# Expert units of a fused model: down products placed between the gate and the up products

**Trace summary.** How to read it: one execution, slowest core, us unless ns; L and a number is a source line. 1 busy time by engine, 2 the same in 40 slices (tenths; PEclk the granted TensorE clock), 3 DMA queues, 4 the chain that set the end, 5 groups by cost and what they waited for, 6 DMA issues and landing times.

```text
span 555.2 us, 6729 instructions; the slowest of 8 cores (547.5 to 555.2 us)
## 1 busy us (share of the span) xinstructions
PE 491.4 (88%) x2064; PEld 323.9 (58%) x2064; DVE 412.1 (74%) x612; ACT 257.3 (46%) x426; POOL 348.1 (63%) x327
## 2 busy tenths in 40 slices
PE   3767767999999999694999999998999979988796
PEld 2535433655556564243776777776776557656575
DVE  0489997798888988666589868676666788887434
ACT  0233533434425442213544556554556634435996
POOL 3149855999999999930346675868584636564100
PEclk8799888999999999997799999999999999999899
DMA  8701000101101000000000000000000000000001
GB/s 210 254 27 38 9 30 1 38 1 39 38 1 38 0 1 18 21 0 1 0 1 1 1 1 2 1 1 0 2 2 0 1 1 2 0 1 2 0 1 38
DMA packets 3074, 11.42 MB, mean 21 GB/s; under 512 B 416, under 2 KB 1008, under 8 KB 2784
## 3 DMA queue, kind: packets, MB, share of 16 engines
q1 hardware_dynamic: 2448, 9.84, 5.6%
q10 hardware_dynamic: 288, 0.66, 0.5%
q0 software_dynamic: 304, 0.50, 0.4%
HBM read 10.47 MB, written 0.52 MB: 20 GB/s over the span
## 4 chain that ended last, share of the span: by engine, by line
PE 62%; DVE 20%; issue 6%; ACT 5%; POOL 3%; DMA 3%; DVEq 0%; ACTq 0%; POOLq 0%
PE bank L1188 10%; PE bank L1347 8%; PE bank L1349 7%; PE bank L1348 7%; PE bank L1209 6%; DMA shape_c<-in_shape_c 3%; PE bank L1378 2%; PE bank L1114 2%; PE bank L1099 2%; DVE work L1922 2%; DVE work L1914 2%; PE bank L1270 1%; PE bank L1557 1%; PE bank L1249 1%; DVE work L1629 1%
## 5 line engine op out<-in xcount | busy, mean ns | idle before, releaser
L641 POOL TENSOR_TENSOR h_lo<-work,h_hi 128x512 fp32r<-128x512 f32 x81 | 105.7, 1308 | 112.6 <-ACT h_hi L877 103.1
L962 ACT ACTIVATE work<-bank,vec 128x512 f32<-128x512 f32 x81 | 55.7, 687 | 84.8 <-PE bank L1349 81.5
L1914 DVE SCALAR_TENSOR_TENSOR work<-bank,vec,work 128x512 f32<-128x512 f32 x72 | 54.0, 750 | 35.5 <-ACT work L962 28.0
L1347 PE MATMUL bank<-t_hi,w_lo 128*128 128x512 f32 x162 | 78.5, 485 | 0.0
L526 POOL TENSOR_TENSOR work<-work 128x1024 f32<-128x1024 f32 x23 | 61.4, 2688 | 15.9 <-ACT work L709 9.5
L1349 PE MATMUL bank<-t_hi,w_hi 128*128 128x512 f32 x162 | 65.4, 404 | 0.0
L1348 PE MATMUL bank<-t_lo,w_hi 128*128 128x512 f32 x162 | 65.3, 403 | 0.0
L1922 DVE TENSOR_TENSOR work<-work,bank 128x512 f32<-128x512 f32 x72 | 49.5, 687 | 16.0 <-PE bank L1378 13.0
L877 ACT ACTIVATE h_hi<-work 128x512 fp32r<-128x512 f32 x81 | 50.6, 625 | 19.2 <-DVE work L1922 12.7
L526 POOL TENSOR_TENSOR x<-work 128x1024 f32<-128x1024 f32 x26 | 51.7, 1988 | 1.4 <-POOL b_part L550 0.3
L1696 DVE TENSOR_TENSOR work<-bank,work 128x512 f32<-128x512 f32 x36 | 24.3, 688 | 18.3 <-PE bank L1188 11.9
(11 more groups left out here) (326 smaller groups left out, 1088.7 us busy)
## 6 DMA issues: line engine op xcount, KB each, us to landing
xT<-in_keys_x SPq DMA_DIRECT2D x8, 512.0 KB, 3.5
x<-in_token_x SPq DMA_DIRECT2D x1, 1792.0 KB, 24.5
x<-in_w_moe SPq DMA_DIRECT2D x1, 1728.0 KB, 19.6
x<-in_token_x SPq DMA_DIRECT2D x1, 512.0 KB, 11.5
tern_w<-in_tern_w SPq DMA_DIRECT2D x1, 512.0 KB, 3.3
out<-work SPq DMA_DIRECT2D x4, 128.0 KB, 1.9
w_l<-in_w_l SPq DMA_DIRECT2D x1, 458.0 KB, 24.3
shape_c<-in_shape_c ACTq DMA_DIRECT2D x1, 384.0 KB, 14.8
```

Source lines behind the costliest of these rows:

```text
L641: pl.tensor_tensor(h_lo[v % DEEP][:], hid[v % DEEP], h_hi[v % DEEP][:].bitcast(F32), ALU.subtract).then_inc(s("h_lo_done"), 1)
L962: a.activation(silu[v % DEEP], bank[:, v % 2, :], ACT.Silu, bias=vcol("b1", u) if u < PAIRS else vcol("sb1")).then_inc(s("silu_done"), 1)
L1347: mm(to, w_lo[:, blk, :], hi, start=start, stop=False)
L1914: v_.scalar_tensor_tensor(upb[v % DEEP], bank[:, 2 + v % 2, :], vcol("b3", u), silu[v % DEEP], ALU.add, ALU.mult).then_inc(s("up_done"), 1)
```

**Starting point.**

| what | value |
|---|---|
| time, median of 3 runs | 553.88 us (553.54 to 554.25) |
| profiled execution: its own time | 557.04 us |
| span of its slowest core, core 0 | 555.2 us (cores 547.5 to 555.2) |
| granted TensorE clock of core 0, mean | 0.956 |
| busy share, core 0 | PE 88%, DVE 74%, POOL 63%, ACT 46% |
| chain that ended last | PE 62%, DVE 20%, issue 6%, ACT 5%, POOL 3% |

**Reference program.**

```python
    x = _layernorm(x + _L0_attn_ref(x, W_qkv, W_out))
    # _L0_ffn_ref: 16 experts of 64 hidden features, top 2, and one shared expert of 128
    for e in range(E):
        h = jax.nn.silu(xf @ w1[e].T + b1[e]) * (xf @ w3[e].T + b3[e])
        y = y + gatew[:, e:e + 1] * (h @ w2[e].T + b2[e])
    hs = jax.nn.silu(xf @ sw1.T + sb1) * (xf @ sw3.T + sb3)
    y = y + hs @ sw2.T + sb2
    # then layernorm, _L1_attn_ref (conv, SSM scan, MLP), layernorm, _L1_ffn_ref (ternary), layernorm
```

**Modification.** The function that issued the gate and the up product of a unit is cut in two. Between the two the down product of unit v - 3 is issued, for units 3 to 80; the last three down products stay where they were. The first down product, ahead of `project(NF - 1)` now, waits for the last read of bank 6.

```diff
-            def experts_up(v):
+            def experts_gate(v):
                 t, u = divmod(v, UNITS)
                 k = t % 2
                 if u == 0:
...
                 ge(pe, s("silu_done"), v - 1)
                 three(bank[:, v % 2, :], GATE_B + u, t_hi[k][:], t_lo[k][:], True, True).then_inc(s("gate_ps"), 1)
+
+            def experts_up(v):
+                t, u = divmod(v, UNITS)
+                k = t % 2
                 ge(pe, s("up_done"), v - 1)
                 three(bank[:, 2 + v % 2, :], UP_B + u, t_hi[k][:], t_lo[k][:], True, True).then_inc(s("updone_ps"), 1)
...
                 if u == 0:
                     ge(pe, s("moe_done"), t - 1)
+                    if t == 0:
+                        pe.wait_ge(s("xoT_sb"), NF)
...
             for v in range(END):
                 if v < UNITS * NF:
+                    experts_gate(v)
+                    if LAG <= v < UNITS * NF:
+                        experts_down(v - LAG)
                     experts_up(v)
...
                 if v == 12:
                     router(NF - 1)
-                if v >= LAG:
+                if v >= UNITS * NF:
                     experts_down(v - LAG)
                 if v < UNITS * NF:
                     spread_gates(v)
```

**Outcome.** Change in run time: +1.1%.

The changed kernel took 558.91, 559.07 and 562.95 us in three runs; in a fourth, of 602.39 us, the cores of one die had a lower granted clock and took longer, and it isn't used. Beside 553.78 us for the kernel before (median of four runs on the same chip) the ratio is 1.011 (95% interval 1.0072 to 1.0148): slower by 1.1%, some 6 us. The forecast was 555.6 us, at most 557.8.

The account below looks back on a forecast made before the run. The prediction took TensorE to bound most of the expert units. To the 553.78 us before it added about 1.8 us of longer gate-spread waits, giving 555.6 us, range 552.8 to 557.8 us.

Parts of the forecast that it names:

- TensorE bounds the stretch, and only its waits for VectorE can change: 81 expert units: TensorE matmuls run without a gap, except 5.4 and 3.4 us idle in six gate-spread waits, all for VectorE.
- After a wait at the spread, VectorE's two products start 0.5 us later: Expert units after a spread wait: first product moves from 489.94 to near 490.45 us, second from 490.78 to near 491.28.
- These 0.5 us are added to the six waits that the trace of before shows, 1.8 us in all: TensorE's gate-spread waits: at most 6 x 0.5 = 3.0 us added; 3 to 4 of them taken, about +1.8 us.
- The down product puts the up products back by 0.7 us: Each changed expert unit: three down matmuls go ahead of the up products, which end about 0.7 us later.
- Waits of the down product ahead of the up products add little: Down products' waits for their operands, now ahead of the up products, were expected to add little; no size given.
- The way in which it could have ended faster: VectorE's 12.8 us between products frees side work, cutting a third of TensorE's 8.8 us waits: 551.0 us; faster, chance 0.18.

**Why the kernel got slower, and by more than forecast.**

The main cause of the measured 1.1% is that VectorE gets each unit's up products later, and that TensorE then waits for it at the next gate spreads (the matmul that spreads a unit's routing weights over the partitions). With TensorE's program as before the change and VectorE's first product alone held back until the down product behind the up products was done, the kernel took 1.67% more (1.43 to 1.9%), and the expert units fell behind at three of the places where the changed kernel's do: by 1.3, 0.7 and 1.2 us at units 13 to 16, 28 to 33 and 74 to 80, where the changed kernel loses 1.0, 0.7 and 1.1.

The traces show why a shift of a few tenths of a us costs that much. At each of the three places a side instruction of VectorE, shifted against GpSimd's computation of a low part (the rest that is left when hidden values are split in two for the matmuls), now starts while GpSimd's instruction runs and takes about 1 us longer: 0.17 to 1.14 us ahead of the spread of unit 13, 0.17 to 1.25 us ahead of that of unit 28, and 0.69 to 1.66 us ahead of that of unit 77, there on the cores whose clock was at half once more near 485 us. At the first two places this and TensorE's wait stood together on all 32 cores of the four kernels that show either, and neither stood on the 32 cores of the others. No run took GpSimd's work away, so that VectorE is held up by it is read from the traces and not shown by an experiment.

These three places make 2.8 of the 5.0 us by which the change makes the expert stage longer (medians of eight cores), less 0.7 us that the change gains in the first 13 units, so 2.1 net. Three smaller parts follow: 1.4 us from TensorE's clock, 0.9 us at units 40 to 45 and 0.5 us behind unit 80.

Point by point:

- **TensorE bounds the stretch, and only its waits for VectorE can change: right but for two places.** The times from unit 16 to 28, 45 to 62 and 67 to 74 are the same in both kernels, but the loss at units 40 to 45 and the gain at unit 10 are waits for GpSimd.
- **After a wait at the spread, VectorE's two products start 0.5 us later: right.** Before, they started 2.30 and 3.14 us after the spread that ended the wait (487.64 to 489.94 and 490.78 us on core 0). In the changed kernel, on core 2, whose clock was full there, they start 2.86 and 3.65 us after it. Start and duration in its timeline:

```profile
484.98 0.39 PE L1382 MATMUL bank<-work,sel 96*128 96x512 bf16 x1 [2.67 <-DVE work L1931]
...
487.84 0.75 DVE L1923 SCALAR_TENSOR_TENSOR work<-bank,vec,work 128x512 f32<-128x512 f32 x1 [1.16 <-PE bank L1349]
...
488.63 0.69 DVE L1931 TENSOR_TENSOR work<-work,bank 128x512 f32<-128x512 f32 x1
```

- **These 0.5 us are added to the six waits that the trace of before shows, 1.8 us in all: wrong, and the step that failed first.** Four of the six kept their length: 3.03, 2.69, 0.71 and 0.35 us before, 3.02, 2.67, 0.71 and 0.34 after. The loss came where VectorE had been just in time: at the spread of unit 13 it had finished 0.24 us ahead, its products came 1.02 us later, and TensorE waited 0.81 us. Nor is 0.5 us the size of the delay there: 0.97 of the 1.02 us are the one side instruction that took 1.14 us, beginning while GpSimd's low part ran. A sum over waits that already exist can't see such places.
- **The down product puts the up products back by 0.7 us: mis-sized in every ninth unit,** where five more matmuls that open the bank go with it. With only these nine units in the new order the kernel lost nothing up to unit 74 and 1.4 us from 74 to 80, where side work holds VectorE; with only these nine in the old order that loss was gone. Elsewhere the plain 0.7 us of the other units is enough: with the nine back in the old order the losses at units 13 to 16 and 28 to 33 stayed (0.9 and 0.7 us).
- **Waits of the down product ahead of the up products add little: wrong by 0.7 us.** With the matmuls in the old order and only these waits moved ahead, TensorE's wait for the down product's operands rose from 0.6 to 1.3 us at one place, and units 40 to 45 took 0.7 us more. That is most of the 0.9 us that the change costs there.
- **Left out: the clock.** TensorE waits 3.0 us at the spread of unit 63, and the granted clock falls to half, 1.2 GHz, between 0.6 us ahead of its end and 2.0 us behind. Before, it stayed there for 3.4 us, and after the change for 6.8 on seven of eight cores, which costs 1.4 us; the eighth core lost nothing there. With the new order only up to unit 60, and the old one around the wait, it was 6.8 us on all eight; with the old order throughout and eight matmuls more at unit 50 also, and units 62 to 67 lost 1.6 us. So it is the moment of the wait, put back by the earlier delays, and not the new order itself. On the 64 cores of the traces of before, of the change and of the six experiments the low stretch was 3.4 us wherever the wait had begun 4.2 us or more before the clock fell, and 6.8 us wherever it had begun later than that, with one exception (4.0 us before, 3.4 us long). The Trainium skill, TensorE: Matmul & The Clock Gate, in Part 1 on the HAM clock gate, says that the gate's activity window is free-running and doesn't start with the kernel. By that rule an equal wait may cost more or less by when it falls, and the traces agree: with waits of 3.0 to 3.1 us on all 64 cores the low stretches were of 3.4 us on some and of 6.8 us on others.
- **Shorter waits elsewhere gave back 0.7 us in the first 13 units,** which the forecast left out: TensorE's wait for GpSimd's reciprocal roots at unit 10 fell from 1.15 to 0.41 us. In the timeline the three down matmuls of that unit, 0.7 us, ran behind this wait before and run ahead of it now, so they fill it; no run isolates that.
- **The last unit.** From the SiLU of unit 80 to the last high part the change costs 0.5 us. With the old order from unit 61 on it is 0.0, so it belongs to the last units; it fits the up products of unit 80 ending later, but no run isolates that.

The way in which it could have ended faster, VectorE's side work running sooner once the wait between its two products is gone, didn't come. That wait did shrink, from 11.0 to 1.5 us on core 4, but the wait ahead of the first product rose from 22.6 us for the SiLU to 39.7 us for the up products and 3.8 for the SiLU. Waiting had moved to an earlier point of the unit, so nothing was free for side work sooner.

What stays open: the ratio of the whole time depends on the slowest of eight cores, and the clock behind the expert stage adds to it. It stayed at half for 10.2 us on one core of the changed kernel's trace, and on five of eight with nine units in the old order, whose tail then took 2.4 us more. Whether that has the same cause as the longer stretch near 450 us wasn't tried. And no run took GpSimd's low part away from VectorE's side instructions.

**What to carry to other kernels.**

When a matmul group is moved ahead of another, count every instruction that goes with it, its bank's opening and its waits too, and ask of each consumer by how much it was early, not only where the trace already shows a wait: a place with 0.24 us to spare and 1.0 us of delay makes a new wait. Compare the durations of the short instructions too, one by one: here a shift of a few tenths of a us against GpSimd made instructions of 0.17 us take over 1 us, and that, not the shift itself, used up the time to spare. Two products that feed the same engine are best issued so that the last input comes as early as it can, with matmuls that nobody waits for behind it. And read a small change by stages between fixed marks on all cores; here the clock alone moves whole times by 1 to 2.5 us.

**What the runs showed of the hardware.**

Two short VectorE instructions (on 128x4 and 128x8 values) took 0.17 us where no GpSimd instruction ran at their start, and 1.14 to 1.26 us where they started during GpSimd's 128x512 low part; they then ended 0.02 to 0.03 us behind the end of GpSimd's instruction. That was so on all 64 cores of these traces.

An equal wait of 3.0 us on TensorE was followed by 3.4 or 6.8 us at half clock, depending on how long before the clock's fall it began, in a kernel whose work was otherwise the same (eight extra matmuls, 1.7 us, far ahead of it). It costs 1.4 to 1.6 us. So 1.7 us of work far from any wait cost 3.3 us.

The granted clock showed only two levels in all these stretches, 1.00 and 0.50 of 2.4 GHz; windows between them straddle a change. The Trainium skill, TensorE: Matmul & The Clock Gate, Part 1, has the same two states, half and full, and these traces agree.
